# Routing from logits tile by tile, block order in eight stretches, weights loaded at a change of expert, and the 48-row products in pairs

### What does this kernel compute?

```python
# x: 2048 x 256, 60 experts of 176 hidden columns, TOP_K = 4
gu = x @ se_gate_up_w.T                       # shared expert, 704 hidden columns
shared = jax.nn.silu(gu[:, :I_sh]) * gu[:, I_sh:] @ se_down_w.T
shared = shared * jax.nn.sigmoid(x @ shared_gate_w.T)
probs = jax.nn.softmax(x @ gate_w.T, axis=-1)
weights, sel = jax.lax.top_k(probs, TOP_K)
for each expert e:
    gu_e = x @ w13_e.T
    h = jax.nn.silu(gu_e[:, :I]) * gu_e[:, I:]
    sparse += cw_e[:, None] * (h @ w2_e.T)    # cw: the top-4 weights, zero elsewhere
return shared + sparse
```

### Which lines change?

- The logits are copied out tile by tile, and the eight largest and their indices are taken from them at once, under the logit matmuls. The exponentials and the division act on the chosen values. One-hots and masks come before the first shared step, and the ranking matmuls after shared step 1 (step 6 before).
- The block order is now in eight stretches, one for each slot: the slot takes 15 or 16 consecutive blocks of the sorted order. A slot's weights are loaded at the start of its stretch and afterwards only where the expert changes (a conditional DMA). The 48 last down rows lie twice in the weight tile, on partitions 0 to 47 and 64 to 111 (1248 columns, 992 before; the tensor `rest` is gone). The shared weights have a tile of their own.
- Rows are loaded apart from the weights, into 16 slots of `xn_all`, 13 blocks ahead; the first 16 are issued in the part before, once the scatter is complete.
- The 48-row down products of two blocks are issued together, every second step, from the two partition ranges, and the two results are copied out together.

```diff
-WCOLS = DOWN0 + DIM
+REST0 = DOWN0 + DIM
+WCOLS = REST0 + DIM
...
-            dve.wait_ge(s["logged"], TILES)
-            for b in range(2):
-                last = nc.vector.tensor_copy(logits[:, b * PER_BANK:(b + 1) * PER_BANK, :],
-                                             psL[:, b, 0:PER_BANK * LOG].rearrange("p (i e) -> p i e", e=LOG))
+            for i in range(TILES):
+                dve.wait_ge(s["logged"], i + 1)
+                nc.vector.tensor_copy(logits[:, i, :], psL[:, i % 2, 0:LOG]).then_inc(s["taken"], 1)
+                dve.wait_ge(s["taken"], i + 1)
+                link(nc.vector.max(top_l[:, i, :], logits[:, i, 0:MOE]))
+                last = nc.vector.max_index(top_i[:, i, :], top_l[:, i, :], logits[:, i, 0:MOE])
+            link(last)
+            greatest = top_l[:, :, 0:1]
+            nc.vector.tensor_tensor(top[:, :, :], top_l[:, :, :], greatest.to_broadcast([P, TILES, 8]), ALU.subtract)
+            nc.vector.tensor_tensor(logits[:, :, 0:MOE], logits[:, :, 0:MOE], greatest.to_broadcast([P, TILES, MOE]),
+                                    ALU.subtract).then_inc(s["lready"], 1)
...
-                    o = (j % PER_BANK) * LOG
+                    if j >= 2:
+                        pe.wait_ge(s["taken"], j - 1)
                     for c in range(CH):
-                        last = nc.tensor.matmul(psL[:, j // PER_BANK, o:o + LOG], xnT[:, c, j * P:(j + 1) * P], gates[:, c, :],
+                        last = nc.tensor.matmul(psL[:, j % 2, 0:LOG], xnT[:, c, j * P:(j + 1) * P], gates[:, c, :],
                                                 start=(c == 0), stop=(c == CH - 1))
                     last.then_inc(s["logged"], 1)
...
+    def place(x, it):
+        return x * FULL + min(x, REMAIN) + it
+
+    def rest_rows(x):
+        return slice(64 * (x % 2), 64 * (x % 2) + REST)
+
+    def load_weights(sp, m, x, lane_start):
+        entry = block_expert[0:1, m, :] if isinstance(m, int) else block_expert[0:1, bass.ds(m, 1), :].rearrange("o m a -> o (m a)")
+        column = 0 if lane_start else 1
+        expert = sp.value_load(entry[:, column:column + 1], min_val=0, max_val=MOE - 1 if lane_start else MOE)
+        sp.dma_start(wide[:, x, :], g["wide_d"][bass.ds(expert, 1), :, :].rearrange("e p n -> p (e n)"),
+                     cond=None if lane_start else expert < MOE).then_inc(arrived[x], 16)
+
+    def row_slot(n):
+
+        return xn_all[:, n % ROW_SLOTS, :]
+
+    def load_rows(sp, n, m, group=0):
+
+        ready, turns = rows_ready[n % ROWS_AHEAD], n // ROWS_AHEAD + group * (ROW_SLOTS // ROWS_AHEAD)
+        if not isinstance(turns, int) or turns:
+            sp.wait_ge(ready, turns * 16)
+        r = slice(m * P, (m + 1) * P) if isinstance(m, int) else bass.ds(m * P, P)
+        sp.dma_start(row_slot(n), scattered_rows[r, :]).then_inc(ready, 16)
...
             sp.wait_ge(s["expert_ready"], 1)
-            sp.dma_start(expert_of, be_u[:, :]).then_inc(s["expert_out"], 16)
-            sp.wait_ge(s["expert_out"], 16)
-            sp.dma_start(block_expert[:, :], expert_of.rearrange("p a -> a p")).then_inc(s["expert_in"], 16)
-            sp.wait_ge(s["expert_in"], 16)
-            for x in range(READY):
-                load_weights(sp, x, x)
+            sp.dma_start(expert_of, be_u[:, :]).then_inc(s["expert_moved"], 16)
+            sp.wait_ge(s["expert_moved"], 16)
+            sp.dma_start(block_expert[:, :, :].rearrange("o p a -> o (p a)"), expert_of.rearrange("p a -> (p a)").unsqueeze(0)).then_inc(s["expert_moved"], 16)
+            sp.wait_ge(s["expert_moved"], 32)
+            for x in range(SLOTS):
+                load_weights(sp, place(x, 0), x, True)
+            sp.wait_ge(s["scattered"], 16 * CHOICES)
+            for n in range(ROW_SLOTS):
+                load_rows(sp, n, place(n % SLOTS, n // SLOTS))
...
-            nc.scalar.activation(pr[:, :, MOE], logits[:, :, MOE], ACT.Exp, scale=-1.0).then_inc(s["exp_done"], 1)
+            nc.scalar.activation(pr[:, :, MOE], logits[:, :, MOE], ACT.Exp, scale=-1.0)
+            nc.scalar.activation(top[:, :, :], top[:, :, :], ACT.Exp).then_inc(s["exp_done"], 1)
...
-                link(nc.vector.tensor_tensor(pr[:, :, 0:MOE], pr[:, :, 0:MOE], small[:, 1, :].unsqueeze(2).to_broadcast(wide_shape), ALU.mult))
-
-            def best():
-                for i in range(TILES):
-                    last = nc.vector.max(top[:, i, :], pr[:, i, 0:MOE])
-                link(last)
-
-            def choices():
-                for i in range(TILES):
-                    last = nc.vector.max_index(top_i[:, i, :], top[:, i, :], pr[:, i, 0:MOE])
-                link(last)
+                link(nc.vector.tensor_tensor(top[:, :, :], top[:, :, :], small[:, 1, :].unsqueeze(2).to_broadcast([P, TILES, 8]), ALU.mult))
...
-                nc.vector.tensor_scalar(be_u[:, :], be[:, 0:1], float(MOE - 1), None, ALU.min).then_inc(s["expert_ready"], 1)
+                nc.vector.tensor_scalar(be_u[:, 0:1], be[:, 0:1], float(MOE - 1), None, ALU.min)
+                nc.vector.tensor_scalar(be[:, 2:3], be[:, 0:1], float(MOE - 1), float(-MOE), ALU.min, ALU.add)
+                link(nc.vector.tensor_scalar(begins[:, :], blocks[:, 1, :], block_no[:, 0:1], None, ALU.is_equal))
+                link(nc.vector.tensor_reduce(be[:, 1:2], begins[:, 0:MOE - 1], AX.X, ALU.max))
+                nc.vector.tensor_scalar(be_u[:, 1:2], be[:, 1:2], be[:, 2:3], float(MOE), ALU.mult, ALU.add).then_inc(s["expert_ready"], 1)
...
-            link(nc.vector.tensor_reduce(small[:, 0, :], routed, AX.X, ALU.max))
-            nc.vector.tensor_tensor(routed, routed, small[:, 0, :].unsqueeze(2).to_broadcast(wide_shape), ALU.subtract).then_inc(s["lready"], 1)
-            pieces = (probabilities, best, choices, one_hots, masks, earlier_tiles, blocks_of_experts, rows_of_tokens, rows_of_choices)
+            one_hots()
+            masks()
+            pieces = (earlier_tiles, blocks_of_experts, rows_of_tokens, rows_of_choices, probabilities)
...
+    b_hidden = sb("d_b_hidden", [P, 2, P])
+    b_rest = sb("d_b_rest", [64 + REST, 2, P])
...
-            def load(n, x):
-                load_weights(sp, n, x)
-                load_rows(n, x)
-
-            def load_rows(n, x):
-                r = slice(n * P, (n + 1) * P) if isinstance(n, int) else bass.ds(n * P, P)
-                sp.dma_start(rows_in[:, x, :], scattered_rows[r, :]).then_inc(arrived[x], 16)
+            def next_loads(n, x, it, r, group, weights=True, rows=True):
+
+                if weights:
+                    sp.wait_ge(s["b_down"], n + 1)
+                    load_weights(sp, place(x, 1) + it, x, False)
+                if rows:
+                    y, back = (x - ROWS_LAG) % SLOTS, 0 if x >= ROWS_LAG else 1
+                    sp.wait_ge(left[y], (it - back) * 16 + 16)
+                    load_rows(sp, (r - back) % 2 * SLOTS + y, place(y, 2 - back) + it, group + 1 + (r - back) // 2)
 
             for x in range(SLOTS):
-                if x < READY:
-                    load_rows(x, x)
-                else:
-                    load(x, x)
-            with sp.Fori(1, LAST) as it:
+                next_loads(x, x, 0, 0, 0, rows=x >= ROWS_LAG)
+            with sp.Fori(0, BODIES - 1) as b:
+                for r in (1, 2):
+                    for x in range(SLOTS):
+                        next_loads(b * ROW_SLOTS + r * SLOTS + x, x, b * 2 + r, r % 2, b + r // 2)
+            for it in (LAST - 2, LAST - 1):
                 for x in range(SLOTS):
-                    sp.wait_ge(left[x], it * 16)
-                    load(it * SLOTS + x, x)
-            for x in range(REMAIN):
-                sp.wait_ge(left[x], LAST * 16)
-                load(LAST * SLOTS + x, x)
+                    y, back = (x - ROWS_LAG) % SLOTS, 0 if x >= ROWS_LAG else 1
+                    next_loads(it * SLOTS + x, x, it, it % 2, it // 2, weights=it + 1 < LAST or x < REMAIN,
+                               rows=it + 2 - back < LAST or (it + 2 - back == LAST and y < REMAIN))
...
+                send(LAST * SLOTS + x, x, LAST * SLOTS + x)
             for x in range(SLOTS):
                 pool.wait_ge(left[x], 16 * (LAST + (x < REMAIN)))
...
-            def turn(n, x, it):
-
-                pe.wait_ge(arrived[x], (it + 1) * IN)
+            def turn(n, slot, group):
+
+                pe.wait_ge(rows_ready[slot % ROWS_AHEAD], (group * (ROW_SLOTS // ROWS_AHEAD) + slot // ROWS_AHEAD + 1) * 16)
                 if not isinstance(n, int) or n >= 2:
                     pe.wait_ge(s["x_back"], n - 1)
                 for c in range(CH):
-                    last = nc.tensor.transpose(psX[:, x % 2, c * P:(c + 1) * P], rows_in[:, x, c * P:(c + 1) * P], ident[:, :])
+                    last = nc.tensor.transpose(psX[:, slot % 2, c * P:(c + 1) * P], row_slot(slot)[:, c * P:(c + 1) * P], ident[:, :])
                 last.then_inc(s["x_tr"], 1)
 
-            def up(n, x):
+            def up(n, x, it):
```

(175 more changed lines are left out.)

18 lines of the change are left out of this document (5 added, 13 removed).

### What did one profiled run look like?

The page is one execution under the profiler, slowest core; times in us unless marked ns, Lnnn a source line. Parts: engine busy times, 40 slices in busy tenths (PEclk is TensorE's granted clock), DMA queues, the critical chain, the costliest instruction groups (busy, mean ns, idle before and its releaser), DMA issues. The chain is left out here.

```text
span 1826.4 us, 34445 instructions
## 1 busy us (share of the span) xinstructions
PE 1491.3 (82%) x11492; PEld 988.5 (54%) x11492; DVE 1336.2 (73%) x2990; ACT 864.5 (47%) x1383; POOL 363.8 (20%) x604
## 2 busy tenths in 40 slices
PE   3476988999755888888788888878999499999990
PEld 2232456767643455555455554546655377777770
DVE  7889778777856999999899999997552133333336
ACT  5300211121026899989889898982211122222220
POOL 0000013222311311111111111110047333333330
PEclk9689999999978899999999999999799799999995
DMA  3120199000024999999999999994022599999987
GB/s 115 50 89 1 26 310 91 13 18 18 19 84 104 164 178 186 174 191 179 182 161 188 178 185 187 172 163 94 1 88 98 167 299 300 295 296 300 297 253 238
DMA packets 563419, 280.93 MB, mean 154 GB/s; under 512 B 469153, under 2 KB 538674, under 8 KB 562130
## 3 DMA queue, kind: packets, MB, share of 16 engines
q1 hardware_dynamic: 535362, 248.20, 63.2%
q0 software_dynamic: 8976, 24.65, 3.5%
q10 hardware_dynamic: 18944, 6.29, 1.6%
HBM read 120.35 MB, written 58.06 MB: 98 GB/s over the span
## 5 line engine op out<-in xcount | busy, mean ns | idle before, releaser
L1218 DVE TENSOR_SCALAR_CACHE_REDUCE c_scores<-c_psS,c_sq 128x1024 f32<-128x1024 f32 x256 | 313.2, 1279 | 20.1 <-POOL c_sq L1117 11.0
L1218 DVE TENSOR_SCALAR_CACHE_REDUCE ctxT<-c_psS,c_sq 128x1024 f32<-128x1024 f32 x256 | 313.7, 1277 | 4.8 <-PE c_psS L1027 3.4
L1027 PE MATMUL c_psS<-c_kh,c_qh 48*128 48x512 bf16 x1024 | 201.4, 395 | 116.8 <-DVE c_scores L1218 61.6
L1186 ACT ACTIVATE c_counts<-c_scores,c_row 128x2048 int16<-128x2048 f32 x128 | 255.6, 1997 | 20.8 <-DMA c_countsD<-c_counts 15.6
L1186 ACT ACTIVATE c_counts<-ctxT,c_row 128x2048 int16<-128x2048 f32 x128 | 255.7, 1997 | 12.0 <-DMA c_countsD<-c_counts 8.8
L1054 PE MATMUL c_psO<-c_countsD,c_vh 128*32 128x128 f16 x3072 | 214.3, 220 | 0.0
L1758 DVE TENSOR_TENSOR d_b_hidden<-d_b_gate,d_psH 128x128 f32<-128x128 f32 x123 | 35.6, 289 | 236.8 <-ACT d_b_gate L1737 236.8
L1694 PE MATMUL d_psH<-d_colsT,d_wide 128*128 128x128 f32 x1476 | 184.9, 275 | 0.0
L1054 PEld LDWEIGHTS c_psO<-c_countsD,c_vh 128*32 128x32 f16 x3072 | 183.4, 97 | 0.0
L1122 POOL TENSOR_SCALAR c_row<-c_row 128x1 f32<-128x1 f32 x256 | 73.9, 289 | 548.8 <-DVE c_scores L1218 281.6
L1694 PEld LDWEIGHTS d_psH<-d_colsT,d_wide 128*128 128x128 f32 x1476 | 172.9, 188 | 0.7 <-issue 0.3
(11 more groups left out here) (249 smaller groups left out, 2294.0 us busy)
## 6 DMA issues: line engine op xcount, KB each, us to landing
d_wide<-in_wide_d SPq DMA_DIRECT2D x123, 496.0 KB, 4.0
d_rows_in<-sorted_x SPq DMA_DIRECT2D x123, 130.0 KB, 4.4
sorted_x<-zeros SPq DMA_DIRECT2D x1, 15744.0 KB, 61.8
ctxT<-sorted_y SPq DMA_DIRECT2D x16, 512.0 KB, 5.1
d_rest<-in_rest_d SPq DMA_DIRECT2D x123, 48.0 KB, 3.8
c_qh<-c_qT SPq DMA_DIRECT2D x14, 384.0 KB, 5.1
keys<-pk_packed ACTq DMA_DIRECT2D x16, 256.0 KB, 2.9
c_qT<-c_staged SPq DMA_DIRECT2D x16, 256.0 KB, 2.8
```

The source lines that it names most:

```text
L1027: nc.tensor.matmul(psS[:, half, r * BLK:(r + 1) * BLK], qh[rows, q, u, i * P:(i + 1) * P], kh[rows, q, u, half * BLK:(half + 1) * BLK], st ...
L1186: nc.scalar.activation(counts[:, j % RING, :], score_row(j), ACT.Exp, bias=row[:, j % RING, 2:3], scale=-1.0, accum_out=sums[:, q, place:p ...
L1218: nc.vector.tensor_scalar(score_row(j)[:, half * HALFW:(half + 1) * HALFW], psS[:, half, :], sq[:, q, 1, i, u:u + 1], None, ALU.mult, ALU. ...
```

### How fast was the old version?

| | |
|---|---|
| median of 3 runs | 1827.61 us |
| profiled execution | 1828.31 us, span 1826.4 us, mean granted clock 0.94 |
| PE / DVE / ACT / POOL busy over the span | 82% / 73% / 47% / 20% |
| 1293 to 1400 us (shared expert) | PE busy 107.00 of 107.00 us |
| 1400 to 1440 us | PE busy 13.88 of 40.00 us, POOL 22.38, clock 0.70 |
| 1600 to 1700 us (routed blocks) | PE busy 100.00 of 100.00 us, clock 1.00, DMA share 0.95, 297 GB/s |
| 1790 to 1827 us (combine) | PE 0.00, DVE busy 29.79 of 37.00 us, DMA share 0.87 |
| `d_wide`, `d_rest`, `d_rows_in` loads | 123 each, of 496, 48 and 130 KB |

### What happened to the run time?

The kernel now needs 3.5% less time.

The kernel after takes 1764.15 us (median of 4 runs, 1763.62 to 1765.93) beside 1827.78 us (1827.32 to 1829.95) for the kernel before in the same comparison: 63.6 us less, ratio 0.9653 with a 95% interval of 0.9641 to 0.9666. The direction was forecast; the size was not.

What follows compares the result with a forecast made beforehand. TensorE was taken to bound the routed stage, and the path through slot numbers and scatter its start. From 1827.6 us, 15 for the earlier start and 31 for pairing came off: about 1781 us, range 1765 to 1799.

Steps and rivals of the forecast that it cites:

- That TensorE bounds the routed stage, and that the weight loads are off its path: Routed stage: TensorE busy without a gap, 2.76 us per block; fewer weight loads (123 to at most 68) bring no time.
- The way to slower that was named: Routed stage: conditional weight load or paired result copies cost 0.8 us per block, near 1880 us; chance of slower 0.04.
- The gain per pair: Routed stage, 48-row products of two blocks: one pass and one switch saved, 0.5 us, times 61, 31 us.
- The forecast's 0.28: Routed stage: estimated cost of one switch of row height on TensorE, some 0.28 us, one saved per two blocks.
- a limit on fp32 passes: Paired 48-row products: issued in order, only the middle passes of two fp32 pairs overlap, saving one pass of 0.22 us.
- the better case: Paired 48-row products: the four passes overlap fully, and the kernel takes near 1768 us.
- Its other edge: Paired 48-row products: the row halves do not overlap at all, and the kernel takes near 1800 us.
- The start of the stage: Ahead of the routed blocks: slot numbers ready 19 us sooner, 4 us taken back, 15 us gained.
- 4 us given back: Start of routed stage: deducted because shared matmuls end nearly with the scatter and sixteen row loads precede the block barrier.

### Why the time fell, and further than forecast

**The main cause** is the pairing of the 48-row down products. Each block of 128 rows ends with a product over only 48 rows; the kernel after issues those of two blocks together, from separate partitions. TensorE was busy without a gap through the middle of the routed stage before (1500 to 1700 us) and still is; the pairing took 0.76 us of its time out of every two blocks (5.51 us before, 4.75 after), and the stage became 45.5 us shorter. With the pairing alone put back to one product per block, the stage took 348.2 us, as in the kernel before (348.1), and the kernel 1807.21 us instead of 1764.15.

**That TensorE bounds the routed stage, and that the weight loads are off its path: right.** With the weights of all 123 blocks loaded, at 380 GB/s instead of 208 to 257, the kernel took 1761.45 us, no longer than with half of them left out. The way to slower that was named, that a conditional load or the result copies made two at a time would hold TensorE by 0.8 us per block, did not come about: the copies held it once, for 0.6 us, in the last block.

**The gain per pair: the step that failed.** The prediction held that the passes of two fp32 products issue in order, so that only one of four could run beside another. It took one pass, 0.22 us, and one switch between row heights (128 to 48 rows and back), 0.28 us: 0.5 us per pair, 31 us. The size of a pass was right. But both passes of the second product run beside those of the first. With both products on the same 48 partitions the four instructions took 1.13 us, on separate partitions 0.70: 0.43 us per pair, 25.6 us over the stage. In the trace the first passes of both products start together, at 1601.8 us, and the second passes at 1602.1. Half as many switches gave the other 20.0 us, 0.33 us per pair. The forecast's 0.28 had been read up to the start of the next transposes; these two themselves take 0.27 us behind a 48-row product (1431.52 to 1431.79) and 0.21 behind a 128-row one (1433.56 to 1433.77), which is about the 0.05 missing. The sum is 0.76, not 0.5. So the stage gave 14.5 us more than forecast, of the 17.6 by which the gain as a whole was underestimated (46 forecast, 63.6 measured).

The attention stage of the trace before already showed two 48-row bf16 matmuls, one pass each, ending together in 0.39 us. The prediction carried the overlap over but added a limit on fp32 passes that no row supported, and named the better case only as an edge (1768 us). Its other edge, near 1800 us with no overlap at all, does not follow from its own terms: 15 us and 61 switches of 0.28 are 32 us, about 1796. The run with both products on the same partitions took 1788.06 us.

The Trainium skill says, in "TensorEngine Tiling (Array Packing)", Key Properties, that "Different tiles can execute LdWeights and Matmul in parallel" and that changing the tiling mode, not only the tile, drains TensorE. The trace agrees with the first by the 0.43 us, and with a cost of the second kind by the 0.33 us per pair that half as many changes of height saved.

**The start of the stage: right in mechanism, somewhat small.** Ahead of the routed blocks VectorE works out the slot numbers, GpSimd scatters the rows by them, and only then can TensorE begin. The slot numbers set it. With the routing pieces put back to their old steps, the slots came 22.9 us later than in the kernel after, the routed stage began 22.9 us later, and the kernel took 1784.80 us instead of 1764.15. The forecast was 19 us sooner for the slots and 4 us given back by the sixteen row loads issued ahead of the barrier; measured were 20.5 and 2.0. From slots to first transposes it took 96.5 us before (1343.74 to 1440.28) and 98.6 after (1323.26 to 1421.83). The sixteen loads take 9.26 us to issue, but they begin 2.57 us behind the last scatter (1409.55 to 1412.12), where the kernel before asked for its first rows 8.18 us behind it (1429.96 to 1438.14), so only 2.0 us are lost.

The shared expert's matmuls now end at 1417.88, 4 us before the stage begins, so little more is to be had from still earlier slots. They also end 4.0 us later than before (1413.88): they start 2.3 us later (1294.36 for 1292.01), behind the maxima and indices that VectorE now takes ahead of them, and TensorE once waits 1.48 us for VectorE ahead of the ranking. The kernel does not pay for that here, as TensorE still has to wait for the rows. In the run with the old steps, maxima and indices were still taken early, and the slots came 2.4 us later than in the kernel before (1346.16 for 1343.74): what gains is the earlier steps, for which the early maxima make room.

**The sum**: 18.4 us at the start and 45.5 us in the stage are 63.9 us, of 63.6 measured. Within the stage two small terms nearly cancel. From the first transposes to the first down product it took 5.1 us before (1440.28 to 1445.42) and 6.6 after (1421.83 to 1428.38), with TensorE's granted clock at 0.50 for longer. From the first down product to the end it took 342.9 us before, 341.9 with the pairing alone put back, and 296.1 after: 45.8 us are the pairing's, and about 1 us is that of the other changes together.

Whether the stretches and the rows loaded 13 blocks ahead do anything for the paired kernel was not tried. Without the pairing, together with the conditional load, they were worth at most about 1 us.

### What carries over to other kernels?

- A matmul with few rows cost TensorE as much time as a full one: the two passes of a 48-row product took 0.43 us, those of a 128-row product 0.44. Two of them from different blocks, on separate row ranges and into separate PSUM banks, ran in the time of one, and are worth collecting for that even if one has to wait a block: here 45 us of 348 at the price of weight rows stored twice.
- Price a pairing as two separate terms, the overlap and the fewer changes of height; a copy with both on one row range tells them apart.
- Bytes saved on a DMA that is never waited for bring no time, even where the DMA engines look nearly full: 62 of 123 weight loads left out changed nothing (1764.15 us, and 1761.45 with all of them).

### What did the runs show of the hardware?

- **fp32 products on separate row ranges overlap fully.** Each has two passes, and all four passes of two products fit into 0.70 us, the time of one product alone; on the same partitions they took 1.13 us. Over the stage TensorE's busy time on them halved, from 85.6 to 43.6 us. The first line is of the kernel before, the second of the kernel after:

```profile
L1703 PE MATMUL d_psY<-d_rest,d_b_hidden 48*128 48x256 f32 x246 | 85.6, 428 | 0.0
```

```profile
L1735 PE MATMUL d_psY<-d_wide,d_b_rest 48*128 48x256 f32 x246 | 43.6, 428 | 0.0
```

The mean of one is 428 ns in both: none ran faster, they ran side by side.

- **The change between 128-row and 48-row products shows as idle time of the weight load.** In the waits of the kernel before, then of the kernel after, ahead of the 48-row load and of the transposes' load that follows:

```profile
PEld d_psY L1703 <- issue: 40.8, 123, 0.3
PEld d_psX L1684 <- issue: 38.8, 117, 0.3
```

```profile
PEld d_psY L1735 <- issue: 20.5, 62, 0.3
...
PEld d_psX L1713 <- issue: 19.9, 60, 0.3
```

It is 0.33 us each time; the number of times halved. This idle time shows where the changes are, but it is not their price: it fell by 39.2 us in all (79.6 to 40.4), and half as many changes gave back 20.0 us.

- **A DMA busy share of 0.95 was not the limit.** The kernel before moved 297 GB/s at that share; the kernel with every weight load made moved 380 GB/s at 1.02, with weights landing 6.0 us after issue (4.0 before), and TensorE did not wait for it. The Trainium skill lists 425 GB/s for one core's transfers of 16 MB ("DMA: Bandwidth & Descriptors", Measured); 380 GB/s lies below that and is no measure of the limit here.

- **A short idle time ahead of a stage cost more at half the clock than a long one.** In the kernel before TensorE had been idle for 26.40 us, the granted clock was 0.50 when its first transposes came at 1440.28, and it was back at 1.00 from 1444 on. In the kernel after TensorE had been idle for 3.95 us, the clock was still 1.00 (1417 to 1421), fell to 0.50 as the transposes came (1422 to 1427) and was back at 1.00 from 1429 on. With the routing at its old steps, 29.06 us idle, the first down product again came 5.2 us behind the first transposes (1444.77 to 1450.00), not 6.6, which is why that stage was 1.3 us shorter.
